# Causal mask inside the decay-log product of a chunked scan, and new instruction orders for five engines

### What does this kernel compute?

```python
NH, HD, SS, NG, CHUNK = 128, 64, 128, 8, 128
dA = swapaxes(dtc, 2, 3) * A[None, None, :, None]
cs = cumsum(dA, axis=-1)
seg = cs[..., :, None] - cs[..., None, :]
tri = tril(ones((L, L), dtype=bool))
Lmat = where(tri, exp(seg), 0.0)
xdt = xc * dtc[..., None]
scores = einsum('bclhn,bcshn->bchls', Cc, Bc) * Lmat
Ydiag = einsum('bchls,bcshp->bclhp', scores, xdt)
```

### What was edited?

The mask goes into the log product. Of its 128 contraction rows the kernel used 64 + 48, of them rows 3 to 63 empty. Now 61 of these and two more hold, on the right, -1e30 in the first r columns of every 64, and on the left a 1 from token r on; their product adds a multiple of -1e30 above the diagonal. A block is now 8 heads by 64 tokens, not 4 heads by 128. For the first 64 tokens only 64 rows are computed, exponentiated and multiplied, and the other 64 rows of `dec` are set to zero once. The identity product with the mask is gone. `cs_r` and `cs_l` have two buffers, loaded by 8 transfers per chunk, where there were 4. `y_diag` waits once per half of the heads, for both of its blocks. The orders of all engines in the scan are laid out anew, and the load of `gate_b` moves from one group of loads to another.

```diff
+SUB = CHUNK // 2
+MASK_ROWS = [*range(3, 64), 64 + 3 * GHM, 64 + 3 * GHM + 1]
+SEL_ROWS = 64 + 3 * GHM + 2
...
+        def dec_part(q):
+            high, cols = (CHUNK, slice(SUB, CHUNK)) if q % 2 else (SUB, slice(0, SUB))
+            return dec[0:high, q // 2 * (GHM // 2):(q // 2 + 1) * (GHM // 2), cols], high, cols
...
load_cs:
-                        sp.wait_ge(l_done, upto(i, NL, u, n * NQ))
-                        sp.dma_start(m.cs_r[0:3, :].rearrange("k (h l) -> k h l", h=GHM), ...)
+                        sp.wait_ge(l_done, upto(i, NL, u, n * NQ - NL_AHEAD))
+                        cs_r, cs_l, loaded = m.cs_r[n % CS_RING], m.cs_l[n % CS_RING], cs_loaded[n % CS_RING]
+                        for f in range(2):
+                            at = slice(f * SUB, (f + 1) * SUB)
+                            sp.dma_start(cs_r[0:3, f * GHM * SUB:(f + 1) * GHM * SUB].rearrange("k (h l) -> k h l", h=GHM),
+                                         m.cs_dram[group, :, u % BATCH * QT + n, :, at].rearrange("a h k l -> (a k) h l"))\
+                              .then_inc(loaded, 16)
                         for k in range(3):
+                            rows = cs_l[64 + k * GHM:64 + (k + 1) * GHM, :]
+                            for dst, at in ((slice(0, CHUNK), slice(0, CHUNK)), (slice(CHUNK, CHUNK + SUB), slice(0, SUB))):
+                                sp.dma_start(rows[:, dst], m.cs_dram[group, :, u % BATCH * QT + n, k, at]
+                                             .rearrange("a h l -> (a h) l")).then_inc(loaded, 16)
...
exps and weigh:
-                        act.activation(dec[:, 4 * q:4 * q + 4, :], ps_l[n % 2][:, :]
-                                       .rearrange("p (h n) -> p h n", h=4), ACT.Exp).then_inc(l_exp, 1)
+                        part, high, cols = dec_part(q)
+                        act.activation(part, ps_l[n % 2][0:high, :].rearrange("p (h n) -> p h n", h=GHM // 2),
+                                       ACT.Exp).then_inc(l_exp, 1)
-                        part = dec[:, 4 * q:4 * q + 4, :]
-                        dve.tensor_tensor(part, part, cbm[:, :].rearrange("p (a n) -> p a n", a=1)
-                                          .broadcast_to([P, 4, CHUNK]), ALU.mult).then_inc(m_done, 1)
+                        part, high, cols = dec_part(q)
+                        dve.tensor_tensor(part, part, cbm[0:high, cols].rearrange("p (a n) -> p a n", a=1)
+                                          .broadcast_to([high, GHM // 2, SUB]), ALU.mult).then_inc(m_done, 1)
...
copy_consts:
+                        for k in range(CS_RING):
+                            dve.tensor_copy(m.cs_r[k][:, :], sel_r[0:SEL_ROWS, :]).then_inc(sel_done, 1)
+                            dve.tensor_copy(m.cs_l[k][:, :], sel_l[0:SEL_ROWS, :]).then_inc(sel_done, 1)
+                        dve.wait_ge(sel_done, 2 * CS_RING)
+                        dve.memset(dec[SUB:CHUNK, :, 0:SUB], 0.0).then_inc(sel_done, 1)
...
logs:
-                        pe.matmul(bank[:, :], m.cs_l[:, :], m.cs_r[:, q * 512:(q + 1) * 512], start=True, stop=False)
-                        pe.matmul(bank[:, :], m.ident_bf[:, :], m.mask[:, :], start=False, stop=True)\
-                          .then_inc(l_done, 1)
+                        at = (q % 2 * GHM + q // 2 * (GHM // 2)) * SUB
+                        cs_r, cs_l = m.cs_r[c % CS_RING], m.cs_l[c % CS_RING]
+                        lhs, high = (cs_l[:, 0:CHUNK], CHUNK) if q % 2 else (cs_l[:, CHUNK:CHUNK + SUB], SUB)
+                        pe.matmul(bank[0:high, :], lhs, cs_r[:, at:at + 512], start=True, stop=True).then_inc(l_done, 1)
...
y_diag:
-                            if hh % 4 == 0:
-                                pe.wait_ge(m_done, upto(i, NL, u, c * NQ + hh // 4 + 1))
+                            if k == 0:
+                                pe.wait_ge(m_done, upto(i, NL, u, c * NQ + 2 * h + 2))
...
TensorE's row, one stretch of the new order for the old one:
-                    gate_took(b, 0); proj(b, 12, ps_a[0]); cbm_took(b, 0); y_diag(b, 0, ps_r[1])
-                    xdt_took(b, 7); y_diag(b, 1, ps_r[2]); exp_took(b, 2); logs(b, 4, ps_l[0])
-                    exp_took(b, 3); logs(b, 5, ps_l[1]); gate_took(b, 1); proj(b, 13, ps_a[1])
-                    cbm_took(b, 1); new_state(b, 0, ps_r[0]); exp_took(b, 4); logs(b, 6, ps_l[0])
+                    xdt_took(b, 5); turn(b, 9, ps_r[2]); gate_took(b, 0); proj(b, 12, ps_a[0])
+                    cbm_took(b, 0); y_diag(b, 0, ps_r[0]); exp_took(b, 2); logs(b, 4, ps_l[0])
+                    exp_took(b, 3); logs(b, 5, ps_l[1]); xdt_took(b, 6); cb_product(b, 1, ps_r[1])
+                    xdt_took(b, 7); y_diag(b, 1, ps_r[2]); gate_took(b, 1); proj(b, 13, ps_a[1])
```

More of the change, by code:

```diff
@@ L1365, in mamba_groups_phase @@
         lora_bank = [ps_l[1], ps_a[1], ps_l[1], ps_a[1], ps_r[0], ps_r[1], ps_r[2], ps_out]
-        bias, neg_a, tri, after_tri, ones_mat, sel_l = [late[:, k * P:(k + 1) * P] for k in range(6)]
-        mask_raw = late[:, 768:1280]
+        bias, neg_a, tri, after_tri, ones_mat = [late[:, k * P:(k + 1) * P] for k in range(5)]
+        sel_l = late[:, 640:640 + CHUNK + SUB]
         parts = late[:, 1280:2816].bitcast(BF16).rearrange("p (c k l) -> p c k l", c=TT, k=3)
@@ L1457, in mamba_groups_phase @@
         par_loaded = s("par_loaded")
-        cs_loaded = s("cs_loaded")
+        cs_loaded = [s(f"cs_loaded{k}") for k in range(2)]
         ecs_loaded = s("ecs_loaded")
@@ L1502, in mamba_groups_phase @@
         NPAR_LOADS = 3
-        CS_LOADS = 4
+        CS_LOADS, CS_RING = 8, 2
+        NL_AHEAD = (CS_RING - 1) * NQ
         R_OF = {
-            "turn": (1, 0, 2, 1, 2, 0, 1, 0, 0, 2),
-            "cb": (1, 0, 0, 2),
-            "diag": (1, 2, 2, 1, 0, 1, 1, 1),
+            "turn": (0, 0, 0, 1, 2, 0, 1, 2, 1, 2),
+            "cb": (0, 1, 1, 1),
+            "diag": (0, 2, 2, 0, 2, 2, 2, 1),
             "off": (0, 0, 2, 0, 0, 1, 0, 2),
-            "st": (0, 1, 1, 2, 2, 0),
-            "ssq": (2, 0, 0, 2),
+            "st": (0, 1, 1, 0, 2, 0),
+            "ssq": (1, 1, 2, 0),
         }
@@ new lines, in row @@
+                        load_lora_b(b); load_lora_w(b, 3); load_x(b, 5); load_x(b, 6); load_x(b, 7); store_out(b, 0)
+                        store_out(b, 1); store_out(b, 2); store_out(b, 3); store_out(b, 4); store_out(b, 5)
+                        store_out(b, 6); store_out(b, 7)
+                        return
+                    load_wo(b, 2); load_wo(b, 3); load_w(b, 14); load_w(b, 15); load_cs(b, 2); load_w(b, 16)
+                    load_cs(b, 3); load_wo(b, 4); load_conv(b + 1); load_wo(b, 5); load_w(b, 17); load_w(b + 1, 0)
@@ new lines, in row @@
+                    load_wo(b, 6); load_wo(b, 7); load_ecs(b, 2); load_w(b + 1, 1); load_wo(b + 1, 0)
+                    load_w(b + 1, 2); load_w(b + 1, 3); load_cs(b + 1, 0); load_ecs(b, 3); load_par(b + 1)
+                    load_cs(b + 1, 1); load_w(b + 1, 4); load_w(b + 1, 5); load_w(b + 1, 6); load_w(b + 1, 7)
+                    load_w(b + 1, 8); load_w(b + 1, 9); load_w(b + 1, 10); load_w(b + 1, 11); load_wo(b + 1, 1)
+                    load_ecs(b + 1, 1); load_w(b + 1, 12); load_w(b + 1, 13)
@@ L1741, in _ @@
                     sp.wait_ge(w_loaded[n], 16 * (BATCH * NW // RAW) * MG)
-                sp.wait_ge(cs_loaded, 16 * CS_LOADS * TT * MG)
+                for n in range(CS_RING):
+                    sp.wait_ge(cs_loaded[n], 16 * CS_LOADS * TT // CS_RING * MG)
                 sp.wait_ge(ecs_loaded, 32 * BATCH * NST * MG)
@@ new lines, in row @@
+                    square(b, 0); w_high(b + 1, 2); w_high(b + 1, 3); tap(b + 1, 0); exps(b, 14); exps(b, 15)
+                    yg_high(b, 1); tap(b + 1, 1); square(b, 1); silu(b + 1, 0); yg_high(b, 2); w_high(b + 1, 4)
+                    silu(b + 1, 1); take_b(b + 1); tap(b + 1, 2); square(b, 2); tap(b + 1, 3); silu(b + 1, 2)
+                    x_times_d(b + 1, 0); silu(b + 1, 3); w_high(b + 1, 5); w_high(b + 1, 6); tap(b + 1, 4)
+                    yg_high(b, 3); w_high(b + 1, 7); silu(b + 1, 4); tap(b + 1, 5); x_times_d(b + 1, 1)
@@ L2147, in copy_consts @@
                     def copy_consts():
[L2148 to L2152, removed]
+                        dve.wait_ge(sel_loaded, 32)
+                        for k in range(CS_RING):
[3 more added lines that the diff above has]
+                        dve.memset(dec[SUB:CHUNK, :, 0:SUB], 0.0).then_inc(sel_done, 1)
                     def first_is_done():
@@ new lines, in row @@
+                    x_times_dt(b, 7); weigh(b, 3); take_diag(b, 0); take_cb(b, 1); wo_low(b, 2); weigh(b, 4)
+                    weigh(b, 5); take_diag(b, 1); weigh(b, 6); weigh(b, 7); take_state(b, 0); wo_low(b, 3)
+                    take_state(b, 1); take_diag(b, 2); take_diag(b, 3); take_cb(b, 2); take_off(b, 2); wo_low(b, 4)
+                    wo_low(b, 5); weigh(b, 8); take_state(b, 2); weigh(b, 9); wo_low(b, 6); take_off(b, 3)
```

(64 more changed lines are left out.)

205 lines of the change are left out of this document (74 added, 131 removed).

### What did one profiled run look like?

One profiled execution on the slowest core, in us unless ns is written; L12 is line 12 of the kernel. 1 busy time (PEld: TensorE's weight loads), 2 busy tenths in 40 slices (PEclk: granted clock), 3 DMA queues, 4 the chain that ended last, 5 costly groups with the idle time before them and its releaser, 6 DMA issues.

```text
span 2896.6 us, 43105 instructions
## 1 busy us (share of the span) xinstructions
PE 2759.7 (95%) x14440; PEld 2170.9 (75%) x14440; DVE 1887.8 (65%) x3691; ACT 1514.3 (52%) x2501; POOL 1107.6 (38%) x907
## 2 busy tenths in 40 slices
PE   6999999999998989999999999999999999999998
PEld 5777777777777777778777777777777777777766
DVE  4555655565574447767767767766776767667786
ACT  2433443344345427566566566566566566556552
POOL 2111111111120013545555554654554555554562
PEclk9999999999999988999999999999999999999998
DMA  3110111001102113223223222223213222222221
GB/s 121 56 33 25 29 33 33 25 29 33 40 19 69 55 57 108 76 63 84 75 57 84 74 61 84 71 57 84 74 54 88 70 61 84 70 60 83 69 78 37
DMA packets 111743, 178.11 MB, mean 61 GB/s; under 512 B 25281, under 2 KB 37297, under 8 KB 111473
## 3 DMA queue, kind: packets, MB, share of 16 engines
q1 hardware_dynamic: 111584, 176.05, 21.1%
HBM read 164.72 MB, written 11.27 MB: 61 GB/s over the span
## 4 chain that ended last, share of the span: by engine, by line
PE 53%; DVE 5%; issue 2%; ACT 1%; POOL 1%; DMA 0%; DVEq 0%; SPq 0%; ACTq 0%; POOLq 0%
PE scan_ps_a L87 9%; PE scan_ps_a L89 8%; PE scan_ps_a L88 8%; PE scan_ps_r L2589 4%; PE scan_ps_out L87 4%; PE scan_ps_out L89 4%; PE scan_ps_out L88 4%; PE scan_ps_r L2601 3%; PE scan_ps_r L2612 2%; PE scan_ps_r L2557 2%; PE scan_ps_l L2575 2%; PE scan_ps_l L2576 2%; DVE scan_dec L2223 1%; POOL scan_state L1776 1%; DVE scan_yg_lo L2280 1%
## 5 line engine op out<-in xcount | busy, mean ns | idle before, releaser
L1761 POOL TENSOR_TENSOR scan_w_lo<-scan_w_raw,scan_w_hi 128x512 fp32r<-128x512 f32 x192 | 273.1, 1423 | 339.0 <-ACT scan_w_hi L1893 339.0
L2180 DVE SCALAR_TENSOR_TENSOR scan_cv<-scan_ps_a,scan_conv,scan_cv 128x511 f32<-128x511 f32 (+2 forms) x480 | 358.2, 746 | 30.8 <-ACT scan_cv L1922 19.4
L87 PE MATMUL scan_ps_a<-all_xnT_hi,scan_w_hi 128*128 128x512 f32 x768 | 323.2, 421 | 1.2 <-DVE scan_cv L2180 1.1
L89 PE MATMUL scan_ps_a<-all_xnT_hi,scan_w_lo 128*128 128x512 f32 x768 | 301.3, 392 | 0.0
L88 PE MATMUL scan_ps_a<-all_xnT_lo,scan_w_hi 128*128 128x512 f32 x768 | 300.5, 391 | 0.0
L2223 DVE TENSOR_TENSOR scan_dec<-scan_dec,scan_cbm 128x512 f32<-128x512 f32 x256 | 253.8, 1000 | 63.0 <-ACT scan_dec L1970 61.7
L659 ACT ACTIVATE attn_prob<-attn_prob,attn_row_min 128x128 f32<-128x128 f32 (+3 forms) x256 | 144.2, 563 | 256.6 <-DVE attn_row_min L806 253.4
L87 PE MATMUL scan_ps_out<-scan_wo_hi,scan_yg_hi 128*128 128x512 f32 x512 | 208.1, 406 | 21.5 <-issue 19.2
L89 PE MATMUL scan_ps_out<-scan_wo_hi,scan_yg_lo 128*128 128x512 f32 x512 | 204.6, 400 | 0.0
L88 PE MATMUL scan_ps_out<-scan_wo_lo,scan_yg_hi 128*128 128x512 f32 x512 | 204.3, 399 | 0.0
L595 POOL TENSOR_TENSOR attn_wo_lo<-attn_wo_raw,attn_wo_hi 128x512 fp32r<-128x512 f32 x32 | 41.1, 1285 | 421.2 <-ACT attn_wo_hi L713 421.2
(11 more groups left out here) (345 smaller groups left out, 7414.4 us busy)
## 6 DMA issues: line engine op xcount, KB each, us to landing
scan_w_raw<-in_m_w_in SPq DMA_DIRECT2D x288, 256.0 KB, 2.6
scan_ecs<-ecs_scratch SPq DMA_DIRECT2D x96, 256.0 KB, 4.1
scan_wo_raw<-in_m_w_out SPq DMA_DIRECT2D x64, 256.0 KB, 2.8
attn_wq_raw<-in_w_qk SPq DMA_DIRECT2D x40, 256.0 KB, 2.8
attn_wo_raw<-in_w_o SPq DMA_DIRECT2D x32, 256.0 KB, 2.8
middle_w_raw<-in_w_gate_up SPq DMA_DIRECT2D x24, 256.0 KB, 2.8
val_scratch<-attn_prob SPq DMA_DIRECT2D x16, 256.0 KB, 2.3
attn_val<-val_scratch SPq DMA_DIRECT2D x16, 256.0 KB, 2.6
```

The costliest lines, as they stand in the source:

```text
L87: pe.matmul(out, l_hi, r_hi, start=start, stop=False)
L89: return pe.matmul(out, l_lo, r_hi, start=False, stop=stop)
L1761: pool.tensor_tensor(w_lo[n % RING][:, :, :], w_raw[n % RAW][:, :, :], f32(w_hi[n % RING][:, :, :]), ALU.subtract).then_inc(w_lo_done, 1)
L2180: ins = dve.scalar_tensor_tensor(out=cv[n % 2][:, k:SEQ], in0=bank[:, 0:SEQ - k], scalar=conv_sb[:, n, CONV_K - 1 - k:CONV_K - k], in1=cv[ ...
```

### What were the times without the change?

| | before |
|---|---|
| median of 3 runs | 2890.55 us (2887.79 to 2897.64) |
| the profiled execution: its own time, its span | 2898.36 us, 2896.6 us |
| TensorE matmul busy | 2759.7 us, 95% |
| VectorE busy | 1887.8 us, 65% |
| ScalarE busy | 1514.3 us, 52% |
| GpSimd busy | 1107.6 us, 38% |
| mean granted TensorE clock | 0.980 |

### What was predicted before the run?

The prediction took TensorE to set the pace in the scan. From 2890.6 us it took 56 us of mask-product slots, less 6 us of new waits, so 50 us, giving 2840 us, between 2816 and 2868.

### Faster or slower?

New time over old: 0.9849, so faster.

The new kernel takes 2847.7 us (median of five, 2846.5 to 2852.7) where the kernel before takes 2891.0 us (2887.8 to 2899.1). The ratio is 0.9849, with a 95% interval of 0.9831 to 0.9867: by the ratio 43.6 us less, by the medians 43.2.

A forecast was written before the change was run, and what follows sets the result against it.

The forecast's parts named there:

- Slots: TensorE in the scan: 256 mask products leave, each freeing a start-to-start distance of 0.22 us, 56 us in all.
- 64 rows out of the product: Log product on TensorE: still streams 512 columns; only 64 rows coming out for half the blocks saves nothing.
- Orders: New instruction orders: the uncertain term; old ones left 7 us per 450 unused, little to win; waits take 6 us.
- The later start of the diagonal products: Diagonal products wait for both weighted blocks; a 1.0 us multiply showing in all 128 costs 128 us: 2963 us; slower: 0.07.
- The multiply: Multiply of the decays on VectorE: stays at 256 instructions of 512 elements per partition, 1000 ns each.
- Loads and constants: Twice as many small decay-sum loads, started a chunk earlier by a second buffer; constant copies and memset once, a few us at worst.

### Why was the prediction right in its number and wrong in three of its terms?

The measured gain is 43.6 us (ratio 0.9849, interval 0.9831 to 0.9867), from 2891.0 to 2847.7 us; the prediction had 50 us and 2840 us, in a range of 2816 to 2868. Its sum was: 56 us for the mask products that leave TensorE, nothing for the new shape of the log product, 6 us of new waits. The measured terms are different ones, and their errors cancel: that the number came so close was luck.

The main cause is twofold, and neither half can be left out. With each log product issued twice and all of them 128 columns wide, so that TensorE had as many and as wide products as before, and with all the rest of the change in place, the kernel took 0.9910 of the old time (0.9878 to 0.9942), 26 us less. Issuing each log product once there gave 0.9810 (0.9784 to 0.9835), another 29 us. The 64-column form of half of the log products then took 11 us back: 26 + 29 - 11 = 44 us. Other ways through the same steps give other shares: in the old orders, the mask product's going alone gave 20 us (0.9931), and the whole change without its new orders 3.5 us (0.9988).

Where the time lies can be worked out from the traces, of one execution each. The table takes 14 rows of the scan, from the second row's first sum of squares to the last row's: the time, the time with no product on TensorE, an estimate of what the lower clock cost (half of the time that the trace shows at it), and what is left, in us.

| | 14 rows | no product | half clock | left |
|---|---|---|---|---|
| kernel before | 1496 | 26 | 14 | 1457 |
| new kernel, log products 128 wide and twice | 1468 | 11 | 0 | 1457 |
| the same, once | 1440 | 25 | 2 | 1413 |
| new kernel | 1450 | 18 | 0 | 1432 |
| new kernel in the old orders | 1493 | 50 | 15 | 1428 |
| kernel before, no mask product | 1481 | 47 | 22 | 1412 |
| the same, GpSimd's addition cut to an eighth | 1434 | 19 | 2 | 1413 |

**Slots.** A product's start-to-start distance of 0.22 us, times 256, was taken as the gain, since TensorE was busy for 443 of 450 us. The distance was read rightly: repeated products are again 0.22 us apart, and the last column falls by 44 to 45 us where the sum gives 49 for 14 of the 16 rows. That all of it comes out as time was the wrong step. In the old orders 20 of 56 us came out and in the new ones 29 (40 in the version with 64 columns). Without the mask product in the old orders, TensorE's time without a product rose from 26 to 47 us and the cost of the lower clock from 14 to 22. Its waits for VectorE between 1230 and 2750 us were 37.7 us (20.1 for the multiply of the decays, 17.6 for the low part of the gated output), and behind them came products 0.42 us apart where 0.23 is usual. A second buffer for the load in that chain changed nothing (0.9935 for 0.9931). Cutting GpSimd's addition to an eighth brought the waits to 11 us, the lower clock nearly to nothing and the time to 0.9761, with the same work left on TensorE (1413 and 1412 us). So it was VectorE held up beside GpSimd, or GpSimd's own chain, that took the freed slots: TensorE was nearly full and nearly not the bound, at the same time. In the new orders the freed slots went the same way in part: with 128 columns, TensorE's time without a product rose from 11 to 25 us when the second product left. The largest wait there is another one, 9.6 us for ScalarE's exponential, ahead of 4.0 us for the multiply; what sets them was not tried.

**64 rows out of the product.** The prediction said that computing only 64 rows saves nothing. It saves nothing and it costs: in the new kernel such a log product starts 0.32 us after a projection, and the next one 0.33 us after it, where 0.23 and 0.22 are usual with 128-column weights. Two 64-column products one behind the other are 0.24 us apart, so it is the change of width that costs. Computing all 128 rows, with 64 columns of zeros, took 11 us off the new kernel (2 to 20), and where each log product was issued twice and TensorE had hardly any other wait it took off 22 us. The two agree: the last column of the table falls by 19 us, but once each product is issued once 8 us of that go into waits and half clock. The row that would have shown this was in the trace before: the diagonal products (of the weighted decays with the inputs) have 64-column weights, and one that follows a projection starts 0.32 us after it, where a 128-column product starts 0.23 us after it. The Trainium skill, "TensorEngine Tiling (Array Packing)", Key Properties, says that changing the tiling mode drains TensorE; the trace agrees, at some 0.1 us for each change, if weights of 64 columns count as another mode, which no run here shows.

**Orders.** The prediction said that the old orders left 7 us per 450 unused, "so there is little to win", and charged the new ones 6 us. This is the step that failed most. With TensorE's work as before (1457 us in both lines of the table), the rest of the change gave 26 us; and with everything else of the new kernel in place, the new orders against the old ones are worth 40 us. The idle time hid this in two ways. Products at half clock count as busy: the old kernel fell to the lower clock once in every pair of rows, behind a stall at an output product, and the new one does not fall once between 1170 and 2770 us; the output products' mean is 401 and 390 ns after, 407 and 400 before. In the table that is 14 us, as much as the idle time gives (26 to 11). And 7 us per 450 is little only for one stretch; over the scan it is 26 us, more than half of the gain. Stall and lower clock came once in a pair of rows, and made one row 108.8 us and the other 104.7; with the same products the new orders made both 104.7. How much of this belongs to which engine's order, and whether the new orders need the second operand buffer, was not tried. In the old orders the buffer did not help: TensorE waited 14.3 us for the loads of the log operands, and lost 50 and 15 us in the table where it loses 18 and 0 in the new ones.

**The later start of the diagonal products**, which was to cost up to 128 us on the slower side, cost nothing that can be seen: TensorE waits 1.6 us for VectorE's multiply in the whole scan, and 5.8 us ahead of diagonal products with no releaser shown. **The multiply** was to keep its 1000 ns, and took 1149. Those with no GpSimd instruction beside them kept their length (675 ns, before 683); about as many have one (183 of 256, before 188), but these went from 1115 to 1338 ns. The multiply waits less for its input now, with 13.7 us of idle time ahead of it where there were 63.0. Loads and constants were rightly put aside in the new orders: the copies of the constants with the memset took 5.0 us, once, where they took 2.9 us.

### What carries over to other kernels?

When an engine looks full, ask what the other engines would allow before counting every freed slot as time: look for the waits that are just not seen yet, and for products at half clock that pass as busy. Where the stretch is long, add its idle time up before calling it little. Keep neighbouring products at the same weight width where it is free to do so: here a narrower product among wide ones cost more than the wide one. And test a change of mechanism and a change of order apart: here they gave 29 and 26 us before the 64 columns took 11 back, and the whole mechanism without its orders gave 3.5 us.

### What did the runs show of the hardware?

A change between weights of 128 and of 64 columns costs TensorE about 0.1 us each way (0.32 for 0.23 us going in, 0.33 for 0.22 coming out), although the matmul itself streams 512 columns in both; two products of 64 columns in a row are 0.24 us apart.

A VectorE multiply with both operands in SBUF took 0.68 us alone and 2.83 us beside a GpSimd addition of 2.79 us that started 0.5 us earlier, ending 0.55 us after it (kernel before without the mask product). Over the whole old kernel, 68 of the 256 multiplies overlap no GpSimd record longer than 0.6 us and average 683 ns, and the other 188 average 1115 ns. A VectorE product of a PSUM and an SBUF operand, in the same stretch and beside another GpSimd instruction, kept its 0.68 us. The Trainium skill, "SBUF — State Buffer", Who interferes with whom, states that a VectorE instruction with two SBUF inputs contends with a GpSimd instruction that reads SBUF, that the later one blocks, and that one with a single SBUF input, outside the modes that use two ports, does not contend; the trace agrees with all three, by the 2.83 us, the end 0.55 us after the addition's, and the 0.68 us.

A wait of TensorE of 2.3 us, with 0.5 us more behind it, was followed by products 0.42 us apart for about 3 us, the lower of its two clock levels (1.2 and 2.4 GHz), while the stretches of 450 us on both sides of 1950 us in that run still show a granted clock of 0.98 and 0.99.
